# Own attention's inverse sums: reciprocal written repeated and turned, instead of turned and spread by products

### What is the reference?

```python
# x: 128 x 512 per core; layer norm first
qkv = _layernorm(x) @ w_qkv
xq, xk, xv = heads(qkv)                # 32, 8, 8 heads of 16; rope on xq and xk
scores = einsum('bhsd,bhtd->bhst', xq, repeat(xk, 4)) / sqrt(16)
scores = where(causal, scores, -inf)
probs = softmax(scores, axis=-1)       # the division by the row sums is done after the next line
out = einsum('bhst,bhtd->bhsd', probs, repeat(xv, 4))
x = x + out.reshape(128, 512) @ w_o    # own_out
# then cross attention (w_q, w_k, w_v, w_out of 4096 x 512 each), and the last linear layer
```

### Which lines change?

VectorE's reciprocal now reads each of the 32 sums 16 times and writes 128x512 into `norm`; TensorE turns that in four turns straight into the bank from which ScalarE copies the inverses. The turn of the 128x32 inverses, VectorE's copy of them, the spreading matrix made by GpSimd, the four products and the fill of `rsum` with ones go away. In VectorE's queue the first low half of own_out now stands ahead of the multiplication by the inverses, not behind it.

```diff
-        rsum, rsumT = (sb(n, [P, P], F32) for n in ("rsum", "rsumT"))
...
-        spread = norm[0:SH, :]
...
-        sumsTurnPS = bank[2]
...
@@ gpsimd
                 power(rstd[:, 0:1], var_eps[:, 0:1], s_ln[0], 3, s_rstd[0])
-                pool.wait_ge(s_ident, 2)
-                pool.wait_ge(s_rturn, 1)
-                nc.gpsimd.tensor_copy(spread.rearrange("h (n i) -> h n i", i=HD), identF[0:SH, 0:SH].unsqueeze(2).to_broadcast([SH, SH, HD])).then_inc(s_heads, 1)
...
@@ vector
-                nc.vector.memset(rsum[:], 1.0).then_inc(s_pad, 1)
...
                 own_probsT_out(6)
                 dve.wait_ge(s_exp, SKV)
-                nc.vector.reciprocal(rsum[:, 0:SH], osums[:].rearrange(flat)).then_inc(s_rsum, 1)
+                nc.vector.reciprocal(norm[:].rearrange("p (h i) -> p h i", i=HD), osums[:].rearrange(flat).unsqueeze(2).to_broadcast([P, SH, HD])).then_inc(s_rsum, 1)
                 lo(("value", 2), 0)
                 lo(("value", 2), 1)
                 own_probsT_out(7)
-                dve.wait_ge(s_sumturn, 1)
-                nc.vector.tensor_copy(rsumT[0:SH, :], sumsTurnPS[0:SH, 0:P]).then_inc(s_sumT, 1)
                 lo(("value", 3), 0)
                 lo(("value", 3), 1)
+                lo(("own_out", 0), 0)
                 own_attn_out()
                 for half, chunks in enumerate(HALF_CHUNKS):
                     dve.wait_ge(s_ahi, half + 1)
                     nc.vector.tensor_tensor(ownT_lo[:, chunks.start:chunks.stop].rearrange(flat), xT[:, chunks.start:chunks.stop].rearrange(flat),
                                             ownT_hi[:, chunks.start:chunks.stop].rearrange(flat).bitcast(F32), ALU.subtract).then_inc(s_alo, 1)
-                lo(("own_out", 0), 0)
                 lo(("own_out", 0), 1)
...
@@ tensor
-                def own_turn_sums():
+                def own_turn_inverses():
+
                     pe.wait_ge(s_rsum, 1)
-                    nc.tensor.transpose(sumsTurnPS[:, 0:P], rsum[:], identF).then_inc(s_sumturn, 1)
-
-                def own_spread_inverses():
-
-                    pe.wait_ge(s_sumT, 1)
-                    pe.wait_ge(s_heads, 1)
-                    for c in range(DC):
-                        ins = nc.tensor.matmul(inversePS[:, c * P:(c + 1) * P], spread[:, c * P:(c + 1) * P], rsumT[0:SH, :], start=True, stop=True)
-                    ins.then_inc(s_spread, 1)
+                    turn(inversePS, norm).then_inc(s_spread, 1)
...
                     if s == 11:
-                        own_spread_inverses()
+                        own_turn_inverses()
...
-                    if s == 10:
-                        own_turn_sums()
```

More of the change, by code:

```diff
@@ L211, in decoder_layer @@
             sem(n) for n in ("own_scores", "own_masked", "own_max", "own_exp", "own_probs_turned", "own_probsT_out", "own_weighed", "own_attn_out"))
-        s_heads, s_rsum, s_sumturn, s_sumT, s_spread, s_inverse = (
-            sem(n) for n in ("own_heads_spread", "own_sums_inverted", "own_sums_turned", "own_sumsT_out", "own_inverses_spread", "own_inverses_out"))
+        s_rsum, s_spread, s_inverse = (sem(n) for n in ("own_sums_inverted", "own_inverses_spread", "own_inverses_out"))
         s_kTout, s_valout, s_qTout = (sem(n) for n in ("kT_out", "values_out", "qT_out"))
@@ L618, in _ @@
                 nc.vector.tensor_tensor(krep[:], rot1k, rot2k, ALU.add).then_inc(s_krot, 1)
-                dve.wait_ge(s_pad, 2)
+                dve.wait_ge(s_pad, 1)
                 nc.vector.tensor_scalar(vpad[:, :, HD:2 * HD], own_v, rstd[:, 0:1], None, ALU.mult).then_inc(s_kvcopy, 1)
```

### What does the profiler show before the change?

The page is one execution under the profiler, slowest core; times in us unless marked ns, Lnnn a source line. Parts: engine busy times, 40 slices in busy tenths (PEclk is TensorE's granted clock), DMA queues, the critical chain, the costliest instruction groups (busy, mean ns, idle before and its releaser), DMA issues.

```text
span 161.2 us, 2926 instructions; the slowest of 8 cores (158.6 to 161.2 us)
## 1 busy us (share of the span) xinstructions
PE 154.7 (96%) x1131; PEld 135.8 (84%) x1131; DVE 119.9 (74%) x196; ACT 82.3 (51%) x209; POOL 4.5 (3%) x14
## 2 busy tenths in 40 slices
PE   7999799999999999999999999999999999999993
PEld 7853487988677798999898998898999999997892
DVE  1345144888897997976879979977979796788972
ACT  3104208868995902439283079291057564769210
POOL 2300000000000012000000000000000000000010
PEclk9999999999999999999999999999999999999999
DMA  5999999999999999999999999999978910000001
GB/s 158 108 372 263 327 333 331 327 305 348 320 312 323 355 331 311 274 316 343 352 328 349 318 281 366 342 344 307 340 258 258 348 59 0 0 0 0 0 4 65
DMA packets 10957, 40.60 MB, mean 252 GB/s; under 512 B 1344, under 2 KB 4672, under 8 KB 6976
## 3 DMA queue, kind: packets, MB, share of 16 engines
q1 hardware_dynamic: 10944, 40.42, 77.2%
HBM read 40.15 MB, written 0.26 MB: 251 GB/s over the span
## 4 chain that ended last, share of the span: by engine, by line
PE 79%; DMA 10%; SPq 4%; DVE 4%; issue 1%; DVEq 0%
PE psum L800 32%; DMA raw<-in_key 10%; PE psum L778 9%; PE psum L779 8%; PE psum L780 8%; PE psum L763 5%; PE psum L949 5%; PE psum L987 4%; SPq L269 2%; PE psum L842 1%; SPq L265 1%; PE psum L860 1%; DVE probsT L519 1%; SPq L288 1%; DVE probs L511 1%
## 5 line engine op out<-in xcount | busy, mean ns | idle before, releaser
L490 DVE TENSOR_TENSOR split_lo<-raw,split_hi 128x1024 fp32r<-128x1024 f32 x32 | 37.9, 1216 | 1.8 <-ACT split_hi L340 1.7
L340 ACT ACTIVATE split_hi<-raw 128x1024 fp32r<-128x1024 f32 x32 | 32.3, 1047 | 0.0
L800 PE MATMUL psum<-ctx,raw 128*128 128x128 f32 x256 | 31.0, 276 | 1.2 <-DMA raw<-in_key 1.2
L800 PEld LDWEIGHTS psum<-ctx,raw 128*128 128x128 f32 x256 | 29.7, 192 | 2.0 <-DMA raw<-in_key 1.0
L800 PE MATMUL psum<-xT,raw 128*128 128x128 f32 x256 | 29.9, 275 | 0.0
L800 PEld LDWEIGHTS psum<-xT,raw 128*128 128x128 f32 x256 | 29.4, 192 | 0.2
L372 ACT ACTIVATE xprobs<-xprobs,xnmax 128x128 f32<-128x128 f32 x32 | 12.5, 391 | 30.0 <-DVE xnmax L539 30.0
L349 ACT ACTIVATE probs<-probs,nmax 128x128 f32<-128x128 f32 x32 | 12.4, 389 | 7.6 <-DVE nmax L513 7.5
L511 DVE TENSOR_TENSOR probs<-psum,causal 128x512 f32<-128x512 f32 x8 | 5.5, 687 | 9.7 <-PE psum L842 9.7
L778 PE MATMUL psum<-split_hi,head_hi 128*128 128x512 f32 x28 | 12.3, 438 | 0.0
L778 PE MATMUL psum<-split_hi,cT_hi 128*128 128x512 f32 x28 | 12.1, 431 | 0.0
(11 more groups left out here) (132 smaller groups left out, 231.2 us busy)
## 6 DMA issues: line engine op xcount, KB each, us to landing
raw<-in_query SPq DMA_DIRECT2D x8, 1024.0 KB, 11.0
raw<-in_out SPq DMA_DIRECT2D x8, 1024.0 KB, 10.0
raw<-in_key SPq DMA_DIRECT2D x7, 1024.0 KB, 13.1
raw<-in_value SPq DMA_DIRECT2D x7, 1024.0 KB, 12.9
pos<-in_pos SPq DMA_DIRECT2D x8, 256.0 KB, 11.2
raw<-in_own_q SPq DMA_DIRECT2D x4, 256.0 KB, 8.0
raw<-in_value SPq DMA_DIRECT2D x2, 512.0 KB, 9.4
raw<-in_key SPq DMA_DIRECT2D x2, 512.0 KB, 13.1
```

The lines of the kernel that those rows point to most:

```text
L340: nc.scalar.activation(half_of(split_hi, PLACE[m] % SPLIT, half), half_of(raw, slot(m), half), ACT.Copy).then_inc(s_hi, 1)
L490: nc.vector.tensor_tensor(half_of(split_lo, PLACE[m] % SPLIT, half), half_of(raw, slot(m), half), half_of(split_hi, PLACE[m] % SPLIT, half ...
L800: ins = nc.tensor.matmul(dst[:, h * P:(h + 1) * P], weights, rows[:, c, :], start=c == 0, stop=c == DC - 1)
```

### How fast was the old version?

| | before |
|---|---|
| device time, median of 3 runs | 162.57 us (162.07 to 163.68) |
| span of the profiled execution, slowest core (core 5) | 161.2 us |
| spans of the 8 cores | 158.6 to 161.2 us |
| TensorE busy | 154.7 us, 96% |
| VectorE busy | 119.9 us, 74% |
| ScalarE busy | 82.3 us, 51% |
| GpSimd busy | 4.5 us, 3% |
| TensorE's share of the chain that ended last | 79% |
| mean granted TensorE clock, all cores | 0.998 to 1.000 |

### What was expected?

VectorE, feeding TensorE just in time with almost no slack, was taken to bound the stage, and TensorE the rest. 162.57 + 1.7 = 164.3 us, perhaps a little more: predicted 164.4 us, 8 times in 10 between 163.0 and 166.0 us.

### Faster or slower?

Change in run time: +2.4%.

| | before | after |
|---|---|---|
| device time, executions counted | 162.07 to 163.89 us (6), median 162.95 | 165.01 to 167.44 us (4) |
| ratio to before, 95% interval | 1 | 1.0235, 1.0182 to 1.0288 |
| device time of the profiled execution | not told apart | 165.01 us |
| span of the profiled execution, slowest core | 161.2 us | 163.2 us |
| spans of the eight cores, median | 159.8 us | 162.8 us |

The change made the kernel slower by 2.35%, which is 3.8 us on 162.95 us; the medians of the counted executions, 162.95 and 166.43 us, lie 3.5 us apart.

The account below looks back on a forecast made before the run.

Parts of the forecast that it names:

- The price of the reciprocal: In VectorE's queue ahead of value matrix 2's low halves: 512 columns take about 3.2 us, 2.8 us more than 32.
- TensorE's pause of about 2.7 us: Before value matrix 2, TensorE stands for about 2.7 us waiting for the low halves VectorE makes.
- What is given back: On VectorE: copy of turned sums and its wait (0.28 + 0.31 us), wait for inverses (0.64 us); leaves 1.6 to 1.7 late.
- TensorE's clock: At TensorE's pause before value matrix 2: perhaps a little more time if it costs clock; no size given.
- The stage hangs on VectorE, and nothing behind it absorbs the delay: From own_out's end: the first layer norm hangs on VectorE, then TensorE sets the pace, so 1.7 us reaches the end.
- The strongest other side: The 512-column reciprocal costs only about 1 us; the shorter chain ends own_out some 0.5 us sooner, giving 162.1 us.
- The shorter chain: One turn of the inverses up to own_out: with a cheap reciprocal, own_out ends some 0.5 us sooner.

### Why the prediction fell short

The forecast was slower, 164.4 us with a range of 163.0 to 166.0 us; the direction was right, the size was about half. Measured was 1.0235 of before, which on 162.57 us is 166.4 us.

**The main cause of the outcome** is the reciprocal written 16 times over. Its 512 columns took 3.34 us where 32 had taken 0.34 us, ahead of the low halves that TensorE waited for. When the same inverses were made by a 32-column reciprocal and a copy that repeats them (0.34 + 0.43 us), with all the rest of the change kept, the time was 170.59 us, on a chip on which the kernel before took 170.69 us. When such a reciprocal was added to the kernel before and nothing else was changed, it took 175.55 us on the same chip. About a third of the loss came through TensorE's clock: with idle products in TensorE's pause, on a chip on which the kernel before took 162.56 us, the changed kernel took 164.79 us instead of 165.98 us.

Point by point:

- *The price of the reciprocal* was worked out from two rows (343 ns for 32 columns, 178 ns for 4) at 5.9 ns a column, 3.2 us in all. Measured: 3.34 us, 6.25 ns a column. Close; 0.17 us short. The price goes by the columns written: the copy that wrote the same 128x512 took 0.43 us, the reciprocal 3.34 us. The Trainium skill, "VectorE: DVE Perf Modes", "Walkthrough: the 8-slice pipeline in each mode", says that the reciprocal is an iterative divide with a repeat count of 8. The trace agrees in so far as a column of it costs several times a column of a copy; that the repeats set the 6.25 ns is not shown.
- *TensorE's pause of about 2.7 us* was right: 2.65 us.
- *What is given back* was one failing step. The prediction took 0.59 us for the copy of the turned sums and its wait and 0.64 us for the wait for the inverses, which the low half made ahead now covers. Both came true on the cores whose clock stayed. But that low half had itself been covering ScalarE's rounding of own_out's second half, and with it moved away VectorE waits 0.52 us there, a term that the prediction left out. So the move gained 0.1 us net, not 0.64: with the order alone changed, the stretch from the start of the reciprocal to the addition of own_out that the layer norm starts from went from 12.77 to 12.66 us. The sum on a core whose clock stayed is 3.00 - 0.59 - 0.64 + 0.52 = 2.3 us, and 15.07 - 12.77 = 2.3 us was measured for the same stretch, against a forecast of 1.6 to 1.7. Of the difference 0.52 us is this wait and 0.17 us the reciprocal.
- *TensorE's clock* was the other failing step, and the larger one in the kernel's time. The prediction had "perhaps a little more" for it and no term in the sum. In the pause or up to 1.0 us behind it the granted clock fell from 1.00 to 0.50, from 2.4 to 1.2 GHz, on six of the eight cores of the profiled execution; products of 512 columns then stood 0.42 us apart instead of 0.23, VectorE waited 0.6 to 0.8 us for the inverses that TensorE turned late, and the stretch took 0.7 to 0.9 us more. The Trainium skill, "TensorE: Matmul & The Clock Gate", Part 1, lists these two levels and says that the default state is throttled and that activity releases it. The trace agrees on the levels. With 2.6 us of idle products put into the pause the clock stayed at full in the stretch on all eight cores of both profiled executions, and the mean clock was 0.998 to 1.000 on every core of the four executions beside the change: 164.79 us, against 165.98 us for the change on the same chip, 1.2 us.
- *Why 1.2 us and not 0.9* stays open. The kernel's time is that of the slowest of eight cores, and some cores lost more than those of the traces: in the eight counted executions of the change five cores had a mean clock of 0.977 to 0.979 and spans of 164.2 to 165.7 us, while with the pause filled no core took over 163.8 us. A core with one fall had a mean of 0.990, so an estimate from these means is that the five spent about twice as long at the lower clock. Where in the span, no trace shows.
- *The stage hangs on VectorE, and nothing behind it absorbs the delay* was right: from the first addition to the end it was 103.3 to 103.6 us before and 103.3 to 103.7 us after.
- *The strongest other side*, a reciprocal of about 1 us with a large fixed part, did not come: the price went by the column. The shorter chain that it spoke of exists, but with a cheap way to repeat the inverses (a copy of 0.43 us) it gained only 0.18 us of the stretch, not 0.5.

### What carries over to other kernels?

Invert first, then repeat: a reciprocal is paid for each column written, so broadcasting its input multiplies its price, here by ten, while a copy of the result cost 0.43 us. In a queue without slack, count an added instruction twice: once as the pause it opens for TensorE, and once more for the clock that may fall in the pause or behind it (here 2.2 us and 1.2 us of the kernel's time). And before a piece of work is moved into a wait, look at what it was covering where it stood: here the 0.64 us won came back as 0.52 us a few instructions later.

### What did the runs show of the hardware?

- A pause of 2.65 us on TensorE, behind a stretch in which it had been busy, was enough for the granted clock to fall from 1.00 to 0.50 on some cores and not on others, with the same instructions at nearly the same times: six of eight cores in one profiled execution, five of eight in another, seven of eight behind a pause of 2.86 us. The fall did not wait for TensorE to be back at work, nor did it always come before that: in the first of these executions it came 0.3 to 0.5 us before the first product behind the pause on three cores and 0.4 to 1.0 us after it on the other three, and behind the pause of 2.86 us it came as late as 1.5 us after it (core 4).
- Twenty-two matrix instructions of idle products in the pause, 2.6 us, kept the clock at 1.00 in the stretch on all eight cores, in two profiled executions on two chips.
- The same half clock cost the stretch 0.7 to 0.9 us in the change, where VectorE had work to do until the inverses came, and 1.4 to 1.6 us in the kernel before with a long reciprocal added, where VectorE waited for TensorE even at full clock.
- On one of the chips the kernel before itself took 170.7 us, with a mean granted clock of 0.92 to 0.97 on its cores. The stretch from the reciprocal to the addition of own_out did not suffer there: with the pause filled it took 15.06 or 15.07 us on that chip and on the other.
